# First attention: one exponential per head, and maxima of both heads at once, on other PSUM banks

### What does this kernel compute?

```python
def _L0_attn_ref(x, Wq, Wk, Wv, Wo):
    q = (x @ Wq.T).reshape(B, S, H, Dh)
    k = (x @ Wk.T).reshape(B, S, H, Dh)
    v = (x @ Wv.T).reshape(B, S, H, Dh)
    q, k = _rope(q, k)
    scores = jnp.einsum('bqhd,bkhd->bhqk', q, k) * scale
    causal = jnp.triu(jnp.ones((S, S), dtype=bool), k=1)
    scores = jnp.where(causal, -jnp.inf, scores)
    attn = jax.nn.softmax(scores, axis=-1)
    out = jnp.einsum('bhqk,bkhd->bqhd', attn, v).reshape(B, S, H * Dh)
    return out @ Wo.T
```

### What does the change do?

For the first attention: (1) the exponential of a granule is two instructions, one for each head, on three banks (0, 1, 2) in rotation, which the turned maxima share; the last 14 granules keep one instruction for both heads. (2) The maxima of both heads go to a pair of banks (3 and 4, or 5 and 6) and are released by one count; VectorE reduces an unmasked pair with one instruction, and a masked pair still with two. (3) TensorE's order becomes scores, two pairs of maxima every second granule, turns, values, as in the second attention. (4) The values go to bank 7, and the projections and weights around the attention move to other banks accordingly.

```diff
-            return (0, 2, 3, 6, 1)[k - 15] if l == 0 and k >= 15 else 2 + k % 6
+            return (0, 1, 7, 2, 0)[k - 15] if l == 0 and k >= 15 else 2 + k % 6
...
+        LAST = [U * len(sched[l][0]) - (14, 18)[l] for l in range(2)]
+        single_tasks, single_at = [], []
         for l in range(2):
+            ng, seq = len(sched[l][0]), []
+            for q in range(AHEAD[l]):
                 if maxima_known(ng, q) is not None:
                     seq += [("nm", maxima_known(ng, q))]
+            for n in range(LAST[l]):
+                seq += [("s", n, 0), ("s", n, 1)]
+                if maxima_known(ng, n + AHEAD[l]) is not None:
+                    seq += [("nm", maxima_known(ng, n + AHEAD[l]))]
+            single_tasks.append(seq)
+            single_at.append({t: k for k, t in enumerate(seq)})
+
+        def exps(l, n):
+
+            return 2 * min(n, LAST[l]) + max(0, n - LAST[l])
...
+                def single(task):
+
+                    k = single_at[l][task]
                     if k >= 3:
+                        before = single_tasks[l][k - 3]
+                        if before[0] == "s":
+                            pe.wait_ge(s[f"exp_done{l}"], 2 * before[1] + before[2] + 1)
                         else:
                             pe.wait_ge(s[f"nm_copied{l}"], before[1] + 1)
                     return k % 3
...
-                    banks = [bank_of(("mx", v, n + a)) for a in range(2)]
+                    k = (v * nch + n) // 2
+                    if k >= 2:
+                        pe.wait_ge(s[f"mx_reduced{l}"], k - 1)
                     for a in range(2):
-                        mm(PS[:, banks[a], 0:w], QT[64 * a:64 * a + 64, r, P * i:P * i + P],
-                           KT[64 * a:64 * a + 64, r, 512 * c:512 * c + w], start=True, stop=True).then_inc(s[f"mx_full{l}"], 1)
+                        last = mm(PS[:, 3 + 2 * (k % 2) + a, 0:w], QT[64 * a:64 * a + 64, r, P * i:P * i + P],
+                                  KT[64 * a:64 * a + 64, r, 512 * c:512 * c + w], start=True, stop=True)
+                    last.then_inc(s[f"mx_full{l}"], 1)
...
+                    both = n >= LAST[l]
+                    if n == LAST[l]:
+                        pe.wait_ge(s[f"mx_reduced{l}"], U * ng)
+                        pe.wait_ge(s[f"nm_copied{l}"], U)
+                    if both:
+                        pe.wait_ge(s[f"exp_done{l}"], exps(l, max(n - 1, LAST[l])))
+                        banks = [2 * (n % 2) + a for a in range(2)]
+                    else:
                         banks = [single(("s", n, a)) for a in range(2)]
-                    if n >= 2:
-                        pe.wait_ge(s[f"exp_done{l}"], n - 1)
                     diag = l == 0 and j >= 4 * half
-                    last = [mm(PS[:, 2 * (n % 2) + a, q0:512], KT[64 * a:64 * a + 64, r, P * j:P * j + P],
+                    last = [mm(PS[:, banks[a], q0:512], KT[64 * a:64 * a + 64, r, P * j:P * j + P],
                                QT[64 * a:64 * a + 64, r, 512 * half + q0:512 * half + 512], start=True, stop=not diag) for a in range(2)]
...
+                    if not both:
+                        last[0].then_inc(s[f"st_full{l}"], 1)
                     last[1].then_inc(s[f"st_full{l}"], 1)
...
                         both = l == 1 or j < 4
-                        if l == 0 and not (both and half == 1):
+                        if not both:
                             maxima(q)
                         if g == 0:
                             pe.wait_ge(s[f"m_in_{u % 2}{l}"], 32 * (u // 2 + 1))
                         scores(u, g)
-                        if l == 1 and half == 0:
+                        if both and half == 0:
                             maxima(q)
                             turns(q)
                             maxima(q + 1)
-                        elif l == 1:
-                            turns(q)
-                        elif not both:
-                            turns(q)
-                        elif half == 1:
-                            turns(q - 1)
-                            maxima(q)
+                        else:
                             turns(q)
...
-                    A(PB[:, 2 * (j % 2) + half, :, q0:512], PS[:, 2 * (n % 2):2 * (n % 2) + 2, q0:512], ACT.Exp, scale=scale)\
-                        .then_inc(s[f"exp_done{l}"], 1)
+                    if n >= LAST[l]:
+                        act.wait_ge(s[f"st_full{l}"], exps(l, n + 1))
+                        A(PB[:, 2 * (j % 2) + half, :, q0:512], PS[:, 2 * (n % 2):2 * (n % 2) + 2, q0:512], ACT.Exp, scale=scale)\
+                            .then_inc(s[f"exp_done{l}"], 1)
+                        return
+                    for a in range(2):
+                        act.wait_ge(s[f"st_full{l}"], 2 * n + a + 1)
+                        A(PB[:, 2 * (j % 2) + half, a, q0:512], PS[:, single_at[l]["s", n, a] % 3, q0:512], ACT.Exp, scale=scale)\
+                            .then_inc(s[f"exp_done{l}"], 1)
...
                     if l == 0 and 512 * c + w == P * (i + 1):
-                        spill = 512 * (a + 2 * (i % 2))
-                        if v * nch + n > 2:
-                            dve.wait_ge(s[f"mx_reduced{l}"], v * nch + n - 2)
-                        V.tensor_tensor_reduce(HXF[:, spill:spill + w], PS[:, bank, 0:w], CAUSAL[:, 512 - w:512], 1.0, -3e38, ALU.add, ALU.max,
-                                               dst[:, v % 2, a, i:i + 1]).then_inc(s[f"mx_reduced{l}"], 1)
+                        if k >= 2:
+                            dve.wait_ge(s["mx_reduced0"], k - 1)
+                        for a in range(2):
+                            spill = 512 * (a + 2 * (i % 2))
+                            last = V.tensor_tensor_reduce(HXF[:, spill:spill + w], PS[:, bank + a, 0:w], CAUSAL[:, 512 - w:512], 1.0, -3e38,
+                                                          ALU.add, ALU.max, dst[:, v % 2, a, i:i + 1])
                     else:
-                        V.tensor_reduce(dst[:, v % 2, a, i:i + 1], PS[:, bank, 0:w], AX.X, ALU.max).then_inc(s[f"mx_reduced{l}"], 1)
+                        last = V.tensor_reduce(dst[:, v % 2, :, i], PS[:, bank:bank + 2, 0:w], AX.X, ALU.max)
+                    last.then_inc(s[f"mx_reduced{l}"], 1)
```

More of the change, by code:

```diff
@@ L559, in project @@
                     pe.wait_ge(s[f"hT_copied{l}"], g + 1)
-                    if k >= 6 and bank >= 2:
-                        name, value = freed[l][order[l][(12, 13, 10)[k - 16] if l == 0 and k >= 16 else k - 6]]
+                    if l == 0 and k == 19:
+                        name, value = freed[0][order[0][15]]
+                        pe.wait_ge(s[name], value)
+                    elif k >= 6 and bank >= 2:
+                        name, value = freed[l][order[l][(11, 12)[k - 17] if l == 0 and k >= 17 else k - 6]]
                         pe.wait_ge(s[name], value)
@@ L574, in project @@
                     last.then_inc(s[f"proj_psum{l}"], 1)
-                for k in (9, 11, 14) if l == 0 else range(len(order[1]) - 6, len(order[1])):
+                for k in (9, 10, 13, 14) if l == 0 else range(len(order[1]) - 6, len(order[1])):
                     name, value = freed[l][order[l][k]]
@@ L609, in max_pair @@
                     i, c, _, w = chunks[n]
[L610 to L618, removed]
-                    banks = [bank_of(("mx", v, n + a)) for a in range(2)]
+                    k = (v * nch + n) // 2
+                    if k >= 2:
+                        pe.wait_ge(s[f"mx_reduced{l}"], k - 1)
                     for a in range(2):
-                        mm(PS[:, banks[a], 0:w], QT[64 * a:64 * a + 64, r, P * i:P * i + P],
-                           KT[64 * a:64 * a + 64, r, 512 * c:512 * c + w], start=True, stop=True).then_inc(s[f"mx_full{l}"], 1)
+                        last = mm(PS[:, 3 + 2 * (k % 2) + a, 0:w], QT[64 * a:64 * a + 64, r, P * i:P * i + P],
+                                  KT[64 * a:64 * a + 64, r, 512 * c:512 * c + w], start=True, stop=True)
+                    last.then_inc(s[f"mx_full{l}"], 1)
                 def turn_maxima(v):
-                    bank = single(("nm", v)) if l else bank_of(("nm", v))
+                    bank = single(("nm", v))
+                    if l == 0 and v == 0:
+                        pe.wait_ge(s["weights_copied"], 3)
+                        pe.wait_ge(s["mod_rows_copied"], 1)
                     pe.wait_ge(s[f"nm_split{l}"], v + 1)
@@ L632, in scores @@
                     r, n = u % RING, u * ng + g
[L633 to L643, removed]
-                        banks = [single(("s", n, a)) for a in range(2)]
[L645 to L648, removed]
-                    if n >= 2:
-                        pe.wait_ge(s[f"exp_done{l}"], n - 1)
+                    both = n >= LAST[l]
[6 more added lines that the diff above has]
+                    else:
+                        banks = [single(("s", n, a)) for a in range(2)]
```

(99 more changed lines are left out.)

55 lines of the change are left out of this document (9 added, 46 removed).

### What does the profiler show before the change?

How to read it: one execution, slowest core, us unless ns; L and a number is a source line. 1 busy time by engine, 2 the same in 40 slices (tenths; PEclk the granted TensorE clock), 3 DMA queues, 4 the chain that set the end, 5 groups by cost and what they waited for, 6 DMA issues and landing times.

```text
span 1341.8 us, 20414 instructions
## 1 busy us (share of the span) xinstructions
PE 1155.1 (86%) x6774; PEld 612.7 (46%) x6774; DVE 1059.7 (79%) x2048; ACT 872.2 (65%) x1558; POOL 293.5 (22%) x402
## 2 busy tenths in 40 slices
PE   6598888894888986858888888889998999999997
PEld 3222232232567752311111111113777777787876
DVE  7688888846889859399899999894887787777786
ACT  6366666663312222718888888887776787887885
POOL 5445100013001010320000000221133333333323
PEclk9699999997799988959999999999998999999999
DMA  5111111102000000010101111000102212121120
GB/s 155 40 29 36 36 33 35 31 7 65 1 0 0 0 1 0 14 37 19 29 21 32 23 27 27 23 6 6 64 1 75 53 33 64 33 44 52 32 72 24
DMA packets 61377, 42.92 MB, mean 32 GB/s; under 512 B 41079, under 2 KB 50426, under 8 KB 59098
## 3 DMA queue, kind: packets, MB, share of 16 engines
q1 hardware_dynamic: 61274, 41.63, 12.5%
HBM read 23.83 MB, written 1.18 MB: 19 GB/s over the span
## 4 chain that ended last, share of the span: by engine, by line
PE 54%; DVE 19%; ACT 13%; issue 10%; DMA 1%; SPq 1%; POOL 0%; DVEq 0%; ACTq 0%; POOLq 0%
PE PS L672 15%; PE PS L646 6%; ACT PB L1214 6%; PE PS L868 5%; PE PS L1002 4%; PE PS L1004 4%; PE PS L1003 4%; PE PS L621 4%; DVE HML L1926 3%; ACT HMH L1419 2%; ACT XH L1416 2%; DVE X L1739 2%; DVE NMA L1583 2%; PE PS L860 1%; PE PS L569 1%
## 5 line engine op out<-in xcount | busy, mean ns | idle before, releaser
L1214 ACT ACTIVATE PB<-PS 128x512 f32<-128x512 f32 x476 | 258.3, 594 | 50.5 <-PE PS L646 37.7
L1926 DVE TENSOR_TENSOR HML<-XH,HMH 128x512 fp32r<-128x512 f32 x256 | 198.6, 791 | 80.6 <-ACT HMH L1419 77.9
L672 PE MATMUL PS<-PB,VA 128*32 128x512 f32 (+3 forms) x1792 | 253.2, 563 | 0.0
L1416 ACT ACTIVATE XH<-PS,B 128x512 f32<-128x512 f32 x256 | 182.5, 713 | 40.0 <-PE PS L1004 38.2
L1219 ACT ACTIVATE PB<-PS 128x1024 f32<-128x1024 f32 (+1 forms) x192 | 149.7, 813 | 86.1 <-PE PS L656 84.6
L1419 ACT ACTIVATE HMH<-PS,B 128x512 fp32r<-128x512 f32 x256 | 183.9, 718 | 0.0
L1568 DVE TENSOR_REDUCE NMA<-PS 128x2 f32<-128x1024 f32 x128 | 156.9, 1225 | 31.7 <-PE PS L615 29.4
L1568 DVE TENSOR_REDUCE NMB<-PS 128x2 f32<-128x1024 f32 x128 | 155.7, 1216 | 0.0
L2276 POOL TENSOR_TENSOR hT<-hT,HX 128x512 f32<-128x512 f32 x64 | 96.7, 1510 | 268.8 <-DVE HX L1935 268.7
L1580 DVE CUSTOM_DVE_ANT_0 HX<-PS,CAUSAL 128x128 f32<-128x128 f32 (+3 forms) x256 | 115.5, 488 | 30.5 <-PE PS L621 28.5
L646 PE MATMUL PS<-QT,KT 64*128 64x512 bf16 x476 | 94.0, 387 | 48.3 <-ACT PB L1214 48.3
(11 more groups left out here) (299 smaller groups left out, 1818.9 us busy)
## 6 DMA issues: line engine op xcount, KB each, us to landing
PB<-chosen SPq DMA_DIRECT2D x16, 1024.0 KB, 4.8
KT<-KP SPq DMA_DIRECT2D x192, 32.0 KB, 2.0
QT<-QP SPq DMA_DIRECT2D x192, 32.0 KB, 2.0
hT<-OT SPq DMA_DIRECT2D x64, 32.0 KB
X<-in_L_attn_x SPq DMA_DIRECT2D x2, 512.0 KB, 5.0
CSV<-in_rope SPq DMA_DIRECT2D x1, 1024.0 KB, 7.6
QT<-ZERO SPq DMA_DIRECT2D x32, 32.0 KB, 2.0
QT<-NMT SPq DMA_DIRECT2D x64, 6.0 KB
```

The costliest lines, as they stand in the source:

```text
L672: last = mm(PS[c0:c0 + 32, 6 + l, q0:512], VA[:, v0:v0 + 32], PB[:, 2 * (j % 2) + half, a, q0:512], start=j == 0, stop=j == (3 if l == 0 a ...
L1214: A(PB[:, 2 * (j % 2) + half, a, :], PS[:, single_at["s", n, a] % 3, :], ACT.Exp).then_inc(s["exp_done1"], 1)
L1416: A(HMF[:, f, :], PS[:, 2 + f, :], ACT.Gelu_apprx_tanh, bias=B1[:, e, f:f + 1])
L1926: V.tensor_tensor(HML[:, at, :], HMF[:, f, :], HMH[:, at, :].bitcast(F32), ALU.subtract).then_inc(s["g_lo"], 1)
```

### How long did it take before?

| | us |
|---|---|
| median of 3 runs | 1336.45 (1334.56 to 1337.89) |
| profiled execution, its own time | 1343.55 |
| span of its trace | 1341.8 |
| PE busy | 1155.1 (86%) |
| DVE busy | 1059.7 (79%) |
| ACT busy | 872.2 (65%) |
| POOL busy | 293.5 (22%) |

### What was expected?

The loop through three banks was the new limit: 13.3 us a unit plus 0.9 for copies, 14.2, taken as 14.3; 0.7 us less in some 14.3 units saves 10 us, giving 1326 us, 1314 to 1338 8 times in 10.

### Did it help?

The kernel needs nearly the same time, 0.48% more.

The changed kernel took 1343.81 us (median of 8 executions, 1338.73 to 1345.70) against 1337.17 us for the kernel before (8 executions, 1334.38 to 1339.33): a ratio of 1.0048, with a 95% interval of 1.0032 to 1.0065. The forecast was 10 us less.

The account below looks back on a forecast made before the run.

Parts of the forecast that it names:

- the new period of a unit: First attention: a unit of 12 granules would take 14.3 us, 0.7 us less, in some 14.3 units with maxima.
- the loop through three banks: First attention: a granule's scores wait for the first exponential of the one before; 13.3 us a unit.
- ScalarE's copies: First attention: copies by ScalarE add 0.9 us a unit to the loop's 13.3, giving 14.2 us.
- its gain: First attention: 0.7 us less in each of some 14.3 units that have maxima beside them, 10 us.
- no engine is full: Middle of the first attention, kernel before: in 50 us PE is busy 44.2, DVE 40.0 and ACT 31.5.
- the waits for VectorE would mostly go: First attention: PE writes one pair of maxima while VectorE reduces another, scores first; most of the wait goes.
- the rival: First attention: masked three-bank loop outweighs the maxima's gain; 15.6 us a unit, 9 us more, 1345 us; slower: chance 0.16.
- 1.3 us of work a unit: First attention: single exponentials, narrow ones most, cost ScalarE an estimated 1.3 us a unit, 10.8 in all.
- Head and tail: Start and end of the attention: predicted to change by little.

Follow-up runs that it names:

- a later comparison: The changed kernel, without edit, measured once more against the kernel before: 1344.02 us (12 executions) against 1342.7 us (17 executions), ratio 1.0020.

### Why the prediction of 1326 us was wrong

**The change doesn't move the end of the stage that it rebuilds.** The forecast was 1326 us, 10 us less than before; measured were 1343.81 against 1337.17 us, ratio 1.0048 (1.0032 to 1.0065), and in a later comparison 1344.02 against 1342.7, 1.0020 (0.9998 to 1.0041). In four traces the last copy of the first attention starts at 306.3 and 307.9 us before, and at 306.8 and 307.4 us after. That is the main finding: an earlier start of about 6 us is given back, unit by unit, by a loop that replaced the old one.

**The step that failed: the new period of a unit.** A unit is one batch and one pair of heads; its twelve granules are blocks of scores, eight with keys in the first half of the tokens and then four with keys in the second. The prediction put 14.3 us for a unit, where 15.08 were needed before. It is 15.41. The sum was 13.3 us for twelve granules, each paced by the loop through three banks (scores, first exponential, next scores), and 0.9 for ScalarE's copies. That is 1.11 us a granule: 9.8 us for the first eight with the copies, 4.4 for the last four. In the traces the eight took 9.96 us and the four 5.45. So the loop was priced nearly right where it rules, and of the 1.2 us by which the unit exceeds that sum 1.0 lies in the last four granules, which that loop doesn't pace. Their length is the distance between two exponentials, that of a unit's ninth granule and the first of the next unit (start us, us, engine, line, op). Kernel before, then changed kernel:

```profile
226.94 1.02 ACT L1219 ACTIVATE PB<-PS 128x1024 f32<-128x1024 f32 x1 [1.32 <-PE PS L656]
232.47 1.94 ACT L1219 ACTIVATE PB<-PS 128x1024 f32<-128x1024 f32 x2 [0.82 <-PE PS L656]
```

```profile
224.33 1.09 ACT L1183 ACTIVATE PB<-PS 128x512 f32<-128x512 f32 x2 [0.58 <-PE PS L628]
229.78 2.30 ACT L1183 ACTIVATE PB<-PS 128x512 f32<-128x512 f32 x4 [0.56 <-PE PS L628]
```

**A part of the unit that no bank can shorten.** These four granules are TensorE work end to end, and the prediction spread its gain over them too. They took 5.53 us before and 5.45 changed, 5.53 with the exponentials split alone, 5.32 with the new order alone, 5.45 without the pairs of maxima, and 5.27 even with exponentials of 64 columns: banks, order and ScalarE together move them by less than 0.3 us. Changed kernel (L646 is the values' matmuls, L597 those for maxima, L624 the scores, L628 the mask):

```profile
226.01 0.98 PE PS L646 x4
226.99 0.32 PE PS L597 x2
227.31 0.11 PE PS L624 x2
227.42 0.11 PE PS L628 x4
227.53 0.77 PE PS L646 x4
```

The kernel before has the same steps with the same durations, from 228.54 us on. Even with ScalarE almost free, the whole unit stopped at 14.38 us, above the 14.3 that was forecast, with TensorE busy 92 us of 100. PE busy 88% in the profile before was the sign: it was read as "no engine is full", and was nearly full.

**The eight granules in which a loop does rule.** They needed 9.55 us before, and 14.3 us a unit wanted about 8.8. The prediction was right that the loop through three banks would be the limit there, and that the waits for VectorE would mostly go. The chain of waits of the changed kernel, over two granules (start us, us, what; L1183 is the exponential; "issue" is time in which the engine waited for nothing visible):

```profile
217.69 0.39 PE PS L624 x2
218.08 0.99 PE PS L646 x8
219.07 0.21 PE PS L624 x2
219.29 0.16 PE PS L628 x4
219.44 0.00 ACTq L1182
219.45 0.04 issue
219.49 0.39 ACT PB L1183
219.88 0.14 issue
220.02 0.39 PE PS L624 x2
```

Scores 0.39, values 0.99, the next scores with mask 0.37, an exponential 0.39, and about 0.2 between engines: 2.33 us for two granules, 1.17 each where 1.11 was priced. TensorE works in order, so the values stand between the scores of one granule and those of the next. They cost little there, since the first exponential runs beside them: it ends at 218.75 us, and with the same 0.14 us from there to the next scores these could have begun at 218.9 and did at 219.0. The maxima aren't in this chain at all. In the kernel before, at the same place, it runs through VectorE (L1583 and L1580 are its reductions, L621 the matmuls for maxima, L672 the values):

```profile
219.98 0.68 DVE NMA L1583
220.66 0.58 issue
221.24 0.08 DVE NMB L1580
221.32 0.60 DVE HX L1580
...
222.43 0.14 issue
222.56 0.28 PE PS L621 x2
222.85 0.99 PE PS L672 x8
```

So one wait was traded for another of nearly the same length: between 150 and 250 us TensorE's matmuls were idle 12.0 us before, 11.9 of them before VectorE, and are idle 12.5 us now, 11.3 of them before ScalarE. The waits for VectorE of 18.9 and 19.3 us among the profile's rows before look larger, but are those of weight loads, beside which matmuls still run. Two things show the new loop by itself. Taking 64 columns in each per-head exponential, and nothing else away, brought the eight granules from 9.96 to 9.11 us and a unit from 15.41 to 14.38, so ScalarE is in it. And the maxima run out in the middle of unit 14 (units are counted from 0), so that its fifth to eighth granules run without them. In the kernel before these four fall from 4.91 to 3.43 us there, with the exponentials split on the four old banks from 4.91 to 3.61, and with the new order alone they take 3.43 too. In the changed kernel they fall only from 4.84 to 4.62: without any maxima beside them, the three banks hold the pace, and neither the split nor the order.

**Near the rival, in part by luck.** The prediction named a slower outcome, 15.6 us a unit and 1345 us, with a chance of 0.16. The unit of 15.41 us is near it in kind. That the time came near as well is luck: the longer units cost 4.2 us up to unit 13 and were made good by the earlier start, and what lies between 1337.17 and 1343.81 us doesn't come from this stage, as told below.

**What the parts of the change are worth.** One exponential per head on four banks alone: 15.08 us a unit, 1343.38 us, ratio 0.9998, so nothing. The prediction charged ScalarE 1.3 us of work a unit and rightly kept most of it off the path. The new order alone: 16.27 us, 1368.07 us, because two pairs of maxima in a row on three single banks stop TensorE longer. The new order and three banks without the pairs: 16.96 us, 1373.94 us. The pairs on top: 15.41 us. The steps are 15.08 + 1.19 + 0.69 - 1.55 = 15.41: the pairs mainly repair what the order costs. No run has the pairs with the old order, so what they are worth there isn't shown.

**Head and tail were taken for unchanged.** The first exponential starts at 58.4 us instead of 64.5, because the maxima that run ahead of it stand alone there, without exponentials, and two pairs of banks keep VectorE at work: 11.65 of the 12 us from 44 to 56, against 9.81 before. That is 6 us won that the prediction didn't count. The changed kernel loses part of it again at the other end: unit 14 takes 17.11 us against 15.31, of which 9.75 against 8.00 for its first eight granules, since the maxima run out in it, and with them the old loop through VectorE, while the new one through ScalarE stays. At unit 14's last granules TensorE is at the same point of its work in both kernels, at 285.24 us by the chain of waits.

**Where the measured 6.6 us come from.** Not from this stage. The executions of each kernel fall into groups that go with TensorE's mean granted clock. All executions together, before: 28 of 54 under 1340 us with a mean of 1337.2, the other 26 with a mean of 1344.1. After: 3 of 20 under 1340 us with a mean of 1337.8, the other 17 with a mean of 1344.2. The levels are the same within 0.6 us, though three executions fix the lower one of the changed kernel only roughly; the shares differ. In the first comparison all 8 of before were low and 7 of 8 after were high, and the median took the whole step. The mean clock can't be compared across the two kernels: at 0.950 the kernel before took 1338.1 to 1340.0 us in 11 executions, the changed one 1343.6 to 1344.9 in 7. One reason is in the traces: between 42 and 75 us, where the first attention starts, the mean clock is 0.59 before and 0.64 after, so the changed kernel has less time at the lower level there and needs more elsewhere for the same mean. Two traces of the unchanged kernel before show the step between the first attention's last copy and the second's: 624.5 us in one, 629.7 in the other, with 92 and 102 us at the lower clock level between 300 and 624 us; the changed kernel's has 629.2 and 102. The Trainium skill says, in "TensorE: Matmul & The Clock Gate", the part on the HAM clock gate, that the monitor's window runs free, so that the same kernel gets a varying number of slow matmuls from run to run. The two traces of one kernel agree with it in kind (5.2 us between them). The page says it of a kernel's start; whether the same is behind the stretches in the middle, no run here shows.

**What stays open.** Whether the changed kernel meets the longer low stretches more often because of how its first attention ends, or by chance of these executions. 3 of 20 against 28 of 54 leans to the first, but weakly: the unchanged kernel's own share was 8 of 8, 9 of 19, 3 of 10 and 8 of 17 in its four sets of executions, and no run here varied the phase alone. The later comparison's interval includes no difference.

### What carries over to other kernels?

Before freeing a wait, write the whole loop that takes its place, in the issue order of the in-order engine: whatever that engine issues between the two ends of the new loop is inside it, as far as it doesn't fit beside the other engine's part. A gain worked out for one granule holds only for the granules that the loop paces: find first the stretches in which the matmul engine works without a stop, and leave them out of the sum. Read the idle time of the matmuls, not of the weight loads, which wait while matmuls run. A matmul engine that is 88% busy is nearly full, so ask what the stage costs with the other engine free; shortening one engine's instructions is a cheap test of it. Where executions of one kernel fall into groups several us apart, compare the levels and the shares of the groups and the times of stages in the traces, since a median of eight can take the whole step.

### What did the runs show of the hardware?

- The lower clock level can come in the middle of dense work: with the new order alone TensorE was busy 13.03 of the 16 us before, all at full clock, and then fell to a mean of 0.57 for 4 us (0.50 is the level of 1.2 GHz); such units lasted 17.8 us instead of 16.27. Over 150 to 250 us TensorE was busy 81.22 us there, at a mean clock of 0.95. In the kernel before and the changed one, with TensorE busy 44 us of 50, it never fell between 80 and 306 us. But busy time alone doesn't decide it: without the pairs of maxima TensorE was busy only 78.27 of the same 100 us, and the clock stayed full.
- Two exponentials of 512 columns back to back take 1.08 us (595 ns each by itself), against 1.03 us for one of 1024, so splitting one costs 0.05 us; the narrow ones cost more: 0.45 us for two of 128 columns, against 0.38 for one of 256.
